# TensorE's expert loop: expert numbers kept in registers across turns and loaded in mid-turn

## The chip, the cores and the metric

One NeuronCore of one Trainium2 chip. The metric is the device time of one execution in microseconds (us); the time before is the median of three runs. TensorE does the matrix products and the transposes, VectorE, ScalarE and GpSimd the elementwise work, SyncE (SP) issues most DMAs. Each engine works off its own queue of instructions and meets the others through semaphores.

## The reference, cut to what matters

Two transformer blocks on 8 sequences of 256 tokens with 256 channels (2048 tokens). The second one ends in a mixture of experts: a router picks 4 of 32 experts for each token, and each expert is a clamped SwiGLU of inner size 128.

```python
def _clamped_swiglu(x, wg, wu, wd):
    g = jnp.clip(x @ wg.T, -ALPHA, ALPHA)
    u = jnp.clip(x @ wu.T, -ALPHA, ALPHA)
    return jax.nn.silu(g) * u @ wd.T
...
_, idx = jax.lax.top_k(scores + expert_bias, K)
...
probs = jnp.zeros((T, E), flat.dtype).at[jnp.arange(T)[:, None], idx].set(topv)
```

The result adds the experts' outputs, weighted by probs, and one shared expert to the token. Everything before that (two attentions, a gated low-rank step, the router) is untouched by the change.

## The kernel before

The kernel scatters each token's row to DRAM four times, once into the rows of each of its experts (L900), and then works through blocks of 128 rows, each block of a single expert. How many blocks there are depends on the data; here there are 80. VectorE works out, for each block, its first row (start_i), its expert (eb_i, 96 integers in one partition of SBUF) and the number of groups of four blocks (trips_i, here 20), and raises blocks_ready (L1932 to L1943).

A block goes through these steps:
- SP loads its rows from DRAM into one of four buffers (load_block, L742).
- TensorE transposes them (turn_block, L1634: two products of 128 columns), ScalarE copies the transpose to SBUF (copy_xbT, L1182).
- TensorE multiplies by the gate and up weights of the block's expert (gate_up, L1645: two products of 256 columns in float32, four records in the trace). All experts' weights lie in SBUF, and which slice is read is set by a register.
- VectorE clips (clip, L2158), ScalarE takes a tanh (L1187), VectorE multiplies (product L2163, hidden L2171).
- TensorE transposes the hidden row block (turn_hidden, L1652), ScalarE copies it (copy_hidT, L1199).
- TensorE multiplies by the down weights of the same expert (down, L1656), ScalarE copies the result (store_y, L1193), and GpSimd scatters it to DRAM by token and rank (L936). ScalarE's copy waits until the scatter of the block four before it has landed.

The order on TensorE is written out by hand as a pipeline in steps. Step s is turn_block(s) and gate_up(s - 1), together start_step, then down(s - 3) and turn_hidden(s - 2), together finish_step. Steps 0 to 7 stand in the program one after the other (s in range(8)); then a loop with a count known only at run time, Fori(2, trips - 1), does four steps per turn (four_blocks, here 17 turns), a last pass of four_blocks stands behind it, and a tail of single steps ends it. A turn begins with finish_step of its first step and ends with start_step of the next turn's first step. ScalarE (Fori from 2), VectorE (Fori from LEADING = 10; the turns before stand one after the other in its program) and SP have loops of their own over the same groups of four.

Before, experts_of loads eight expert numbers from eb_i into eight fresh registers of TensorE: once ahead of step 0, at the head of each turn and of the last pass, and once in the tail, between the last turn_hidden of four_blocks and the tail's gate_up. TensorE reads the loop count (block_trips, L538) behind step 8's start, just ahead of the loop.

Within the loop, a value that a semaphore is to reach depends on the turn, so it is computed in a register first, as is the address of a weight slice. The waits of gate_up (xbT_copied) and down (hidT_copied) stand on the register computation of that address; those of turn_block and turn_hidden stand on the products themselves. The value cache of the builder is off, so these computations stand again ahead of each use. All of them and the loads of registers stand on TensorE's queue in program order with the products; the profile shows no row for them.

Of the kernel before, what the change touches and what calls it, by code (L numbers as in the profile page):

```python
# [39 lines left out]
EXPERTS, INNER, TOPK = 32, 128, 4  # L40
# [191 lines left out]
def two_block_kernel(nc, x_in, wqkv0, wproj, bproj, wffn, debias, wdown, center, slope,  # L232
                     wqkv1, bq1, bk1, bv1, router, ebias, wexp_in, out):
    ctx = ExitStack()
    with ctx:
        def sb(name, shape, dt=F32):
            return ctx.enter_context(nc.sbuf_tensor(name, shape, dt))
# [97 lines left out]
        work = cut(exps, 0, TILES * TOPK * EXPERTS, "p (t k e) -> p t k e", t=TILES, k=TOPK)  # L335
        SMALL = ONE_AT + (EXPERTS - 2) * EW
        most = max(size for _, size in BATCHES) * QT * EXPERTS
        lg, soft, ex, ln = (cut(arena, SMALL + i * most, most, tile_expert, t=most // EXPERTS) for i in range(4))
        sbi = cut(arena, SMALL + 2 * most, most, tile_expert, t=most // EXPERTS)
# [69 lines left out]
        eb_i = sb("eb_i", [1, BLOCKS], I32)  # L409
# [128 lines left out]
        def block_trips(eng):  # L538

            eng.wait_ge(blocks_ready, 1)  # L540
            return eng.value_load(trips_i[0:1, 1:2], min_val=0, max_val=BLOCKS // 4 - FEWEST) + FEWEST
# [695 lines left out]
        def _(pe):  # L1237
# [392 lines left out]
            def turn_block(i, q):  # L1630
                p = q % 2
                pe.wait_ge(xb_loaded[q], (i + 1) * 16)
                for k in range(KD):
                    ins = pe.transpose(bank[p][:, k * P:(k + 1) * P], xb[:, q, k * P:(k + 1) * P], ident[:, :])  # L1634
                ins.then_inc(xb_turned, 1)

            def experts_of(first):
                return nc.values_load_multi_w_load_instructions(
                    eb_i[0:1, bass.ds(first, 8)], engines=[mybir.EngineType.PE], min_val=0, max_val=EXPERTS - 1,
                    skip_runtime_bounds_check_because="the vector engine clamps every entry to the last expert")[1]  # L1640

            def gate_up(b, e, p):
                pe.wait_ge(xbT_copied, b + 1)
                for k in range(KD):
                    ins = pe.matmul(bank[2 + p][:, 0:2 * INNER], xbT[:, p, k, :],  # L1645
                                    experts[:, bass.ds(e * EW + k * 2 * INNER, 2 * INNER)],
                                    start=(k == 0), stop=(k == KD - 1))
                ins.then_inc(gu_ready, 1)

            def turn_hidden(b, p):  # L1650
                pe.wait_ge(hid_ready, b + 1)
                pe.transpose(bank[4 + p][:, 0:P], hid[:, p, :], ident[:, :]).then_inc(hid_turned, 1)  # L1652

            def down(b, e, p):
                pe.wait_ge(hidT_copied, b + 1)
                pe.matmul(bank[6 + p][:, 0:D], hidT[:, p, :], experts[:, bass.ds(e * EW + 2 * KD * INNER, D)],  # L1656
                          start=True, stop=True).then_inc(y_ready, 1)

            def finish_step(s, e, n, p, first=8):
                if first >= 3:  # L1660
                    down(s - 3, e[n - 3], 1 - p)
                if first >= 2:
                    turn_hidden(s - 2, p)

            def start_step(s, i, e, n, q, first=8):
                turn_block(i, q)
                if first >= 1:
                    gate_up(s - 1, e[n - 1], 1 - q % 2)

            def four_blocks(i, more):  # L1670

                e = experts_of(4 * i - 4)
                finish_step(4 * i, e, 4, 0)
                for j in range(1, 4):
                    start_step(4 * i + j, i, e, 4 + j, j)
                    finish_step(4 * i + j, e, 4 + j, j % 2)
                if more:
                    start_step(4 * i + 4, i + 1, e, 8, 0)

            e = experts_of(0)  # L1680
            for s in range(8):
                start_step(s, s // 4, e, s, s % 4, s)
                finish_step(s, e, s, s % 2, s)
            start_step(8, 2, e, 8, 0)
            trips = block_trips(pe)
            with pe.Fori(2, trips - 1) as i:
                four_blocks(i, True)
            four_blocks(trips - 1, False)
            end = trips * 4
            e = experts_of(end - 8)  # L1690
            gate_up(end - 1, e[7], 1)
            finish_step(end, e, 8, 0)
            turn_hidden(end - 1, 1)
            down(end - 2, e[6], 0)
            down(end - 1, e[7], 1)

            pe.wait_ge(gu_clipped, end)
            for i, t in enumerate(PE_TILES):
# [11 lines left out]
        def _(dve):  # L1710
# [243 lines left out]
            def pair(n, b, k):  # L1954
                count = b * len(PAIRS[n]) + k
                src = pair_bank[count % 2]
                dve.wait_ge(unit_ready[n], count + 1)
                (qt, h0, nh, nk), (_, h1, _, _) = PAIRS[n][k]
                if n == 0:
                    out = mx[b % 2][:, :, h0:h0 + nh]  # L1960
                    ins = dve.tensor_reduce(out, src.rearrange("p (q h k) -> p q h k", q=QT, k=nk), AX.X, ALU.max)  # L1961
                else:
                    out = mx[b % 2][:, qt, h0:h0 + 2 * nh]
                    ins = dve.tensor_reduce(out, src.rearrange("p (h k) -> p h k", k=nk), AX.X, ALU.max)  # L1964
                ins.then_inc(unit_done[n], 1)
                if k == len(PAIRS[n]) - 1:
                    dve.wait_ge(unit_done[n], count + 1)
                    if b:
                        dve.wait_ge(negT_ready[n], b)
                    step(n, dve.tensor_scalar(neg[:, :, 0, :], mx[b % 2][:, :, :], -1.0, None, ALU.mult))  # L1970
                    dve.scalar_tensor_tensor(out=neg[:, :, 1, :], in0=mx[b % 2][:, :, :], scalar=-1.0, in1=neg[:, :, 0, :],
                                             op0=ALU.mult, op1=ALU.subtract).then_inc(neg_ready[n], 1)
# [326 lines left out]
```

## Time and profile before

| | |
|---|---|
| median of three runs | 647.3 us (647.13 to 647.68) |
| profiled execution | 643.75 us, of which its span is 642.0 us |
| TensorE busy / VectorE / ScalarE / GpSimd | 86% / 67% / 54% / 38% of the span |
| expert loop with its first steps and its tail | about 465 to 615 us of the span |
| gather, weighted sum and output behind it | about 611 to 642 us |

The span runs from the first to the last instruction. An operation's row gives its start, its length, the engine, the line, what it writes and reads, and in brackets how long the engine had been idle before it and what ended that: another engine's line, a DMA, or "issue", which is time in which it waited for nothing that the profile shows. PEld rows are loads of weights into TensorE; one runs beside the product ahead of it. A product in float32 passes more than once, so a group of two passes is one down, a group of four one gate_up.

### The profile page before, as it was taken

What the parts mean: (1) busy time and instruction counts of PE and PEld (TensorE: products, weight loads), DVE (VectorE), ACT (ScalarE), POOL (GpSimd) and SP (SyncE); (2) the same over time, 40 slices, a digit from 0 to 9 for tenths busy, and PEclk for the clock granted to TensorE, in tenths of its full rate; (3) what the DMA queues carried; (4) which work ended last, traced back from release to release, by engine and by line L of the source; (5) the groups of instructions that cost most, each with busy time, mean ns of one, the idle gap of its engine ahead of it and who ended that gap; (6) DMA issues with size and microseconds to landing.
All of it is one profiled execution on the core that took longest, in us unless ns stands there. A gap on an engine that the chain in (4) does not pass through costs nothing.

```text
span 642.0 us, 14151 instructions
## 1 busy us (share of the span) xinstructions
PE 550.7 (86%) x4202; PEld 393.8 (61%) x4203; DVE 432.9 (67%) x1296; ACT 349.6 (54%) x902; POOL 241.7 (38%) x341
## 2 busy tenths in 40 slices
PE   4999898999879699889997986676599999888986
PEld 2565465655469565566766754544477777767864
DVE  4568787887057885677796774345567777767855
ACT  2543477767835677356664555332156665555662
POOL 2343000000332212365535535656425554545530
PEclk9999699999999899999999898887989999999999
DMA  7599707000850007666332252262435454444599
GB/s 251 174 309 285 220 17 187 3 3 3 234 166 1 2 9 235 188 202 200 133 143 93 69 215 82 79 258 83 137 101 150 148 149 148 132 132 132 152 365 343
DMA packets 49536, 95.21 MB, mean 148 GB/s; under 512 B 8580, under 2 KB 40524, under 8 KB 46924
## 3 DMA queue, kind: packets, MB, share of 16 engines
q1 hardware_dynamic: 41804, 75.34, 37.9%
q0 software_dynamic: 7680, 19.21, 8.0%
q8 instruction: 29, 0.48, 0.3%
q14 instruction: 23, 0.19, 0.1%
HBM read 58.54 MB, written 35.59 MB: 147 GB/s over the span
## 4 chain that ended last, share of the span: by engine, by line
PE 46%; DVE 20%; issue 11%; POOL 7%; DMA 7%; ACT 6%; another core or an unknown queue 1%; DVEq 0%; SPq 0%; ACTq 0%; POOLq 0%
PE banks L1443 6%; PE banks L1399 5%; PE banks L1260 4%; PE banks L1464 4%; POOL rows_by_expert L900 4%; DVE mx L1964 4%; PE banks L1335 3%; PE banks L1645 3%; DVE mx L1961 3%; DVE attn_w L2158 2%; PE banks L1266 2%; POOL results_by_rank L936 2%; DMA arena<-results_by_rank 2%; PE banks L1470 2%; PE banks L1656 2%
## 5 line engine op out<-in xcount | busy, mean ns | idle before, releaser
L1115 ACT ACTIVATE arena<-banks 128x512 f32<-128x512 f32 (+1 forms) x256 | 130.0, 549 | 84.3 <-PE banks L1443 45.0
L936 POOL DMA_INDIRECT results_by_rank<-attn_w,goes x80 | 77.4, 967 | 85.1 <-issue 50.0
L1443 PE MATMUL banks<-arena 98*128 98x256 bf16 (+1 forms) x512 | 88.9, 268 | 14.0 <-DVE arena L2060 4.1
L1961 DVE TENSOR_REDUCE mx<-banks 128x4 f32<-128x1024 f32 x64 | 76.1, 1220 | 16.3 <-PE banks L1399 16.2
L1399 PE MATMUL banks<-arena 96*128 96x256 bf16 (+1 forms) x512 | 82.8, 266 | 4.6 <-DVE mx L1964 2.4
L900 POOL DMA_INDIRECT rows_by_expert<-arena,bpb x64 | 63.1, 987 | 58.5 <-ACT arena L1115 25.6
L1645 PE MATMUL banks<-arena,attn_w 128*128 x320 | 84.1, 386 | 0.3 <-issue 0.3
L1443 PEld LDWEIGHTS banks<-arena 98*128 98x128 bf16 x512 | 43.5, 100 | 47.5 <-ACT arena L1115 14.8
L1964 DVE TENSOR_REDUCE mx<-banks 128x4 f32<-128x1024 f32 (+1 forms) x48 | 57.5, 1221 | 20.9 <-PE banks L1403 18.1
L1399 PEld LDWEIGHTS banks<-arena 96*128 96x128 bf16 x512 | 50.4, 100 | 20.7 <-issue 5.6
L1645 PEld LDWEIGHTS banks<-arena,attn_w 128*128 128x128 f32 x320 | 55.5, 194 | 5.2 <-issue 0.8
L1656 PE MATMUL banks<-arena,attn_w 128*128 x160 | 50.1, 395 | 8.8 <-ACT attn_w L1199 5.0
L2158 DVE TENSOR_SCALAR attn_w<-banks 128x256 f32<-128x256 f32 x80 | 34.0, 424 | 30.6 <-PE banks L1645 15.4
L1187 ACT ACTIVATE attn_w<-attn_w 128x128 f32<-128x128 f32 x80 | 24.8, 310 | 51.3 <-DVE attn_w L2158 40.2
L821 POOL DMA_DIRECT2D arena<-negT x24 | 12.1, 509 | 100.5 <-ACT negT L1037 100.4
L1656 PEld LDWEIGHTS banks<-arena,attn_w 128*128 128x128 f32 x160 | 28.2, 189 | 21.4 <-issue 18.4
L1403 PE MATMUL banks<-mask_s,identb 128*128 128x128 bf16 x256 | 40.3, 221 | 0.9 <-issue 0.9
L1464 PE MATMUL banks<-arena 128*17 128x256 f32 x512 | 34.7, 389 | 1.1 <-ACT pvs L1046 1.1
L908 POOL TENSOR_SCALAR_AFFINE_SELECT arena<-arena 128x256 f32<-128x256 f32 x64 | 26.1, 418 | 22.6 <-ACT arena L1115 22.5
L1634 PE MATMUL banks<-ident,pvs 128*128 128x128 f32 x160 | 31.1, 277 | 3.7 <-DMA pvs<-rows_by_expert 3.5
L813 POOL TENSOR_TENSOR arena<-arena 128x512 bf16<-128x512 f32 x16 | 18.2, 1156 | 40.6 <-ACT arena L948 40.6
L1193 ACT ACTIVATE attn_w<-banks 128x256 f32<-128x256 f32 x80 | 31.0, 387 | 3.0 <-DMA results_by_rank<-attn_w,goes 2.7
(245 smaller groups left out, 1099.5 us busy)
## 6 DMA issues: line engine op xcount, KB each, us to landing
arena<-parts_dram SPq DMA_DIRECT2D x72, 256.0 KB, 4.1
pvs<-rows_by_expert SPq DMA_DIRECT2D x80, 130.0 KB
parts_dram<-arena SPq DMA_DIRECT2D x24, 384.0 KB, 3.1
arena<-results_by_rank SPq DMA_DIRECT2D x6, 1024.0 KB, 10.3
arena<-in SPq DMA_DIRECT2D x2, 2304.0 KB
rows_by_expert<-zero SPq DMA_DIRECT2D x1, 4160.0 KB, 23.9
arena<-in SPq DMA_DIRECT2D x2, 1920.0 KB
arena<-in SPq DMA_DIRECT2D x3, 768.0 KB
```

The source lines that it names most:

```text
L900: pool.indirect_dma_start(xs, bass.IndirectOffsetOnAxis(ap=slot[:, t, k:k + 1], axis=0), xn4[:, t, :], None).then_inc(scattered, 16)
L936: pool.indirect_dma_start(ys, bass.IndirectOffsetOnAxis(ap=goes[:, j:j + 1], axis=0), yb[j], None).then_inc(y_stored[j], 16)
L1115: act.activation(p_ring[n][:, i % P_RING, :], st_bank[RING_AT[n]["s", b, s] % 3][:, 0:P_WIDTH[n]], ACT.Exp, scale=HD ** -0.5).then_inc(exp ...
L1399: ins = pe.matmul(dst[:, a * nk:(a + 1) * nk], q_rows(n, slice(0, STACK), h0 + a, b, qt * P, P), k_rows(n, slice(0, STACK), h0 + a, b, 0, ...
L1403: ins = pe.matmul(dst[:, a * nk + nk - P:(a + 1) * nk], identb[:, :], mask_s[:, :], start=False, stop=True)
L1443: ins = pe.matmul(dst[:, at:at + SEQ - q0], keys, q_rows(n, slice(0, ROWS), s, b, q0, SEQ - q0), start=True, stop=(n == 0 or b < POOL_MASKS))
L1464: ins = pe.matmul(pv_bank[rows, col:col + SEQ], vals, p[:, kt * SEQ:(kt + 1) * SEQ], start=(kt == 0), stop=(kt == QT - 1))
L1645: ins = pe.matmul(bank[2 + p][:, 0:2 * INNER], xbT[:, p, k, :], experts[:, bass.ds(e * EW + k * 2 * INNER, 2 * INNER)], start=(k == 0), st ...
L1656: pe.matmul(bank[6 + p][:, 0:D], hidT[:, p, :], experts[:, bass.ds(e * EW + 2 * KD * INNER, D)], start=True, stop=True).then_inc(y_ready, 1)
L1961: ins = dve.tensor_reduce(out, src.rearrange("p (q h k) -> p q h k", q=QT, k=nk), AX.X, ALU.max)
L1964: ins = dve.tensor_reduce(out, src.rearrange("p (h k) -> p h k", k=nk), AX.X, ALU.max)
L2158: dve.tensor_scalar(gu[:, p, :, :].rearrange("p g i -> p (g i)"), bank[2 + p][:, 0:2 * INNER], CLAMP, -CLAMP, ALU.min, ALU.max).then_inc(g ...
```

## The change

The eight registers are allocated once, and load_chosen fills them. expert(n) makes a value of register n where it is used (snap). The loop loads them once a turn, ahead of the third start_step (j == 3), from four blocks further on, and the index n is counted from there on; the last pass and the tail use what the last turn loaded. In the straight part the numbers 0 to 7 are loaded ahead of step 0 as before, and 4 to 11 ahead of step 7. The loop count is read ahead of step 0. Nothing else differs.

```diff
-            def experts_of(first):
-                return nc.values_load_multi_w_load_instructions(
-                    eb_i[0:1, bass.ds(first, 8)], engines=[mybir.EngineType.PE], min_val=0, max_val=EXPERTS - 1,
-                    skip_runtime_bounds_check_because="the vector engine clamps every entry to the last expert")[1]
+            chosen_experts = [pe.alloc_register(f"expert{n}") for n in range(8)]
+
+            def load_chosen(first):
+
+                nc.reg_load(chosen_experts, eb_i[0:1, bass.ds(first, 8)])
+
+            def expert(n):
+                return pe.snap(chosen_experts[n], min_val=0, max_val=EXPERTS - 1)
...
             def four_blocks(i, more):
 
-                e = experts_of(4 * i - 4)
-                finish_step(4 * i, e, 4, 0)
+                finish_step(4 * i, 4, 0)
                 for j in range(1, 4):
-                    start_step(4 * i + j, i, e, 4 + j, j)
-                    finish_step(4 * i + j, e, 4 + j, j % 2)
+                    if more and j == 3:
+                        load_chosen(4 * i)
+                    n = j if more and j == 3 else 4 + j
+                    start_step(4 * i + j, i, n, j)
+                    finish_step(4 * i + j, n, j % 2)
                 if more:
-                    start_step(4 * i + 4, i + 1, e, 8, 0)
-
-            e = experts_of(0)
-            for s in range(8):
-                start_step(s, s // 4, e, s, s % 4, s)
-                finish_step(s, e, s, s % 2, s)
-            start_step(8, 2, e, 8, 0)
+                    start_step(4 * i + 4, i + 1, 4, 0)
+
+            load_chosen(0)
             trips = block_trips(pe)
+            for s in range(7):
+                start_step(s, s // 4, s, s % 4, s)
+                finish_step(s, s, s % 2, s)
+            load_chosen(4)
+            start_step(7, 1, 3, 3, 7)
+            finish_step(7, 3, 1, 7)
+            start_step(8, 2, 4, 0)
             with pe.Fori(2, trips - 1) as i:
                 four_blocks(i, True)
             four_blocks(trips - 1, False)
             end = trips * 4
-            e = experts_of(end - 8)
-            gate_up(end - 1, e[7], 1)
-            finish_step(end, e, 8, 0)
+            gate_up(end - 1, expert(7), 1)
+            finish_step(end, 8, 0)
             turn_hidden(end - 1, 1)
-            down(end - 2, e[6], 0)
-            down(end - 1, e[7], 1)
+            down(end - 2, expert(6), 0)
+            down(end - 1, expert(7), 1)
```

In start_step, finish_step and the calls the list e gives way to expert(n - 1) and expert(n - 3).

## Rows read from the trace of the kernel before

**Rows 1.** The page: TensorE's granted clock in 40 slices, in tenths.
```profile
PEclk9999699999999899999999898887989999999999
```
**Rows 2.** Groups by line, 480 to 612 us: busy, mean ns | idle before, releasers.
```profile
L1656 PE MATMUL banks<-arena,attn_w 128*128 x144 | 45.1, 395 | 8.8 <-ACT attn_w L1199 5.0 <-issue 3.2
```
**Rows 3.** Timeline around the head of the sixth turn: start, length, engine, line.
```profile
514.37 1.03 PE L1645 MATMUL banks<-arena,attn_w 128*128 x4
514.76 0.28 ACT L1199 ACTIVATE attn_w<-banks 128x128 f32<-128x128 f32 x1 [0.18 <-issue]
...
515.60 0.69 PE L1656 MATMUL banks<-arena,attn_w 128*128 x2 [0.20 <-issue]
...
516.13 0.27 PE L1652 MATMUL banks<-ident,attn_w 128*128 128x128 f32 x1
516.13 0.25 PEld L1634 LDWEIGHTS banks<-ident,pvs 128*128 128x128 f32 x2
...
516.35 0.73 PEld L1645 LDWEIGHTS banks<-arena,attn_w 128*128 128x128 f32 x4
516.46 1.03 PE L1645 MATMUL banks<-arena,attn_w 128*128 x4
...
517.32 0.59 PE L1656 MATMUL banks<-arena,attn_w 128*128 x2
...
517.75 0.27 PE L1652 MATMUL banks<-ident,attn_w 128*128 128x128 f32 x1
```
**Rows 4.** Timeline of TensorE: first and last head of 16, then the last pass's.
```profile
486.13 1.03 PE L1645 MATMUL banks<-arena,attn_w 128*128 x4
487.12 0.69 PE L1656 MATMUL banks<-arena,attn_w 128*128 x2
...
597.46 1.03 PE L1645 MATMUL banks<-arena,attn_w 128*128 x4
598.62 0.69 PE L1656 MATMUL banks<-arena,attn_w 128*128 x2
...
604.35 1.03 PE L1645 MATMUL banks<-arena,attn_w 128*128 x4
...
605.41 0.69 PE L1656 MATMUL banks<-arena,attn_w 128*128 x2
```
**Rows 5.** Timeline of the tail, where the old kernel loads expert numbers behind L1652.
```profile
609.80 0.38 ACT L1182 ACTIVATE attn_w<-banks 128x256 f32<-128x256 f32 x1
...
610.82 0.27 PE L1652 MATMUL banks<-ident,attn_w 128*128 128x128 f32 x1
...
611.39 0.73 PEld L1645 LDWEIGHTS banks<-arena,attn_w 128*128 128x128 f32 x4 [0.65 <-issue]
```
**Rows 6.** Timeline: VectorE after reading its loop count, and down behind it.
```profile
537.96 0.42 DVE L2158 TENSOR_SCALAR attn_w<-banks 128x256 f32<-128x256 f32 x1 [1.08 <-issue]
...
539.04 0.69 PE L1656 MATMUL banks<-arena,attn_w 128*128 x2 [0.60 <-ACT attn_w L1199]
```
**Rows 7.** Timeline of the first turn's head: ScalarE's copy and down's weights.
```profile
479.36 0.28 ACT L1199 ACTIVATE attn_w<-banks 128x128 f32<-128x128 f32 x1 [0.79 <-issue]
...
479.91 0.30 PEld L1656 LDWEIGHTS banks<-arena,attn_w 128*128 128x128 f32 x2 [0.92 <-issue]
```
**Rows 8.** Timeline: one of two long waits of ScalarE, and down's weights behind it.
```profile
550.56 0.28 ACT L1199 ACTIVATE attn_w<-banks 128x128 f32<-128x128 f32 x1 [1.59 <-remote]
...
550.98 0.30 PEld L1656 LDWEIGHTS banks<-arena,attn_w 128*128 128x128 f32 x2 [1.69 <-issue]
```
**Rows 9.** Timeline behind a head in VectorE's own loop: clip, hidden, TensorE's weights.
```profile
560.26 0.42 DVE L2158 TENSOR_SCALAR attn_w<-banks 128x256 f32<-128x256 f32 x1 [0.34 <-issue]
...
561.36 0.29 DVE L2171 SCALAR_TENSOR_TENSOR attn_w<-attn_w 128x128 f32<-128x128 f32 x1
...
561.93 0.14 PEld L1652 LDWEIGHTS banks<-ident,attn_w 128*128 128x128 f32 x1
```

More of the change, by code:

```diff
@@ L1657, in down, with finish_step, start_step @@
                           start=True, stop=True).then_inc(y_ready, 1)
-            def finish_step(s, e, n, p, first=8):
+            def finish_step(s, n, p, first=8):
                 if first >= 3:
-                    down(s - 3, e[n - 3], 1 - p)
+                    down(s - 3, expert(n - 3), 1 - p)
                 if first >= 2:
                     turn_hidden(s - 2, p)
-            def start_step(s, i, e, n, q, first=8):
+            def start_step(s, i, n, q, first=8):
                 turn_block(i, q)
                 if first >= 1:
-                    gate_up(s - 1, e[n - 1], 1 - q % 2)
+                    gate_up(s - 1, expert(n - 1), 1 - q % 2)
             def four_blocks(i, more):
-                e = experts_of(4 * i - 4)
-                finish_step(4 * i, e, 4, 0)
+                finish_step(4 * i, 4, 0)
                 for j in range(1, 4):
-                    start_step(4 * i + j, i, e, 4 + j, j)
-                    finish_step(4 * i + j, e, 4 + j, j % 2)
-                if more:
-                    start_step(4 * i + 4, i + 1, e, 8, 0)
-            e = experts_of(0)
-            for s in range(8):
-                start_step(s, s // 4, e, s, s % 4, s)
-                finish_step(s, e, s, s % 2, s)
-            start_step(8, 2, e, 8, 0)
-            trips = block_trips(pe)
+                    if more and j == 3:
[3 more added lines that the diff above has]
+                    finish_step(4 * i + j, n, j % 2)
+                if more:
+                    start_step(4 * i + 4, i + 1, 4, 0)
+            load_chosen(0)
+            trips = block_trips(pe)
+            for s in range(7):
[5 more added lines that the diff above has]
+            start_step(8, 2, 4, 0)
             with pe.Fori(2, trips - 1) as i:
```

## The prediction

> **What bounds the kernel now.** I read the page first: the clock row stays at 9 in the slices of the expert loop [rows 1], so no stall there is a matter of TensorE's clock. Then the costliest groups of the loop's stretch: L1656, the down product, is the only TensorE group with much idle time ahead of it, 8.8 us, 5.0 of it put down to ScalarE and 3.2 to "issue", which is TensorE's own queue [rows 2]. The timeline of one turn of the loop shows where. Inside a turn, down starts 0.86 us after the gate-and-up product starts, and the transpose behind it 0.43 us after down: TensorE has no gap and is the bound. At the head of a turn the same two distances are 1.23 and 0.53 us [rows 3]. So a head loses 0.37 + 0.10 us. There are 16 heads behind a taken branch; the first has a distance of 0.99, the last of 1.16, all lie between 0.99 and 1.40, and the mean is 1.23 [rows 4], so 0.46 us each. The head of the last pass, which is reached by falling out of the loop, loses 0.20 + 0.10.
>
> **What a load costs elsewhere.** The tail is the row that decides this case. There the old kernel loads eight expert numbers behind turn_hidden, exactly where the new one will load inside the turn, and no branch is near. Inside a turn the weights for turn_block begin at the moment when the L1652 product begins, and those of gate_up 0.22 us later [rows 3]. In the tail L1652 begins at 610.82 and the next weights only at 611.39, put down to "issue"; ScalarE's copy that gate_up needs was done at 610.18 [rows 5]. The load with two register computations (the value to wait for, the weights' address) has cost 0.57 us in a straight line. So most of the head's loss is the load itself, and it is not hidden by being away from the branch.
>
> **Removed.** Of the 16 heads, the one at 536.55 brings nothing: down of the next step waits 0.60 us for ScalarE and, through it, for VectorE, which reads its own loop count there [rows 6]. 15 x 0.46 = 6.9. The head of the first turn: ScalarE reads its loop count too and ends its hidT copy at 479.64; down's weights begin at 479.91 [rows 7], and the shortest distance between the two that I find is 0.14 [rows 8], so reading TensorE's count earlier frees 0.13. The last pass 0.30, the tail 0.57. Together 7.9 us.
>
> **Added.** (1) A load per turn, 17 of them, ahead of turn_block in the third start_step. One register computation fewer than in the tail stands behind it. Four such computations and the products between them fit into the 0.75 us from 515.60, where down's product begins at a head, to 516.35, where gate_up's weights begin [rows 3], so one costs between 0 and 0.19; I take 0.07, and the load stalls TensorE by 0.50. Two of the 17 fall into steps where down then waits for ScalarE, which waits 1.5 to 1.6 us for a stored block [rows 8]; those are absorbed. 15 x 0.50 = 7.5. The lower bound of one is 0.35: if the load held up only its user, turn_block would go ahead and gate_up would come at 0.57 instead of 0.22. The upper bound is 0.65: behind the load the queue has no lead, and gate_up's two computations and the copying of the expert number must fit into 0.22 us; at up to 0.12 each they overrun by 0.15.
> (2) The new load in the straight part, with constants to wait for: 0.35 by the same row less two more computations, half of it under ScalarE's late copy that follows [rows 7]: 0.2; bounds 0 and 0.5.
> (3) **What the heads' stall covered.** Branch and load were late together with two others. ScalarE's hidT copy at the head begins late by its own loop and ends at 515.04 [rows 3]; with the 0.14, down could begin at 515.18, and with the 0.10 of a broken stream this is 0.05 behind the 515.23 of a step without a head. 16 x 0.05 = 0.8, bounds 0 and 2.
> VectorE's clip at the head is late too, 0.34 us of "issue", in the turns from 537 on, where VectorE runs its own loop. Its hidden product ended at 561.65, 0.28 before TensorE loaded it as weights [rows 9], and this lead is there only because the head had stalled TensorE by 0.46. Without that stall the lead is -0.18, and turn_hidden waits. I take 0.17 in 7 turns (9, less two behind a long ScalarE wait): 1.2, bounds 0 and 2.
> (4) The reading of the loop count ahead of the first block lies under the wait for the first gathered block; nothing. The copies of expert numbers elsewhere lie under gate_up's products, since the queue is ahead there. No DMA moves, and nothing is put ahead of SP's or GpSimd's queue; both follow TensorE's pace.
> Sum: 7.5 + 0.2 + 0.8 + 1.2 - 7.9 = **+1.8 us**. The profiled execution took 643.75 us (span 642.0), so it would become 645.5; the median of the runs is 647.3, 3.5 higher, and on it the change gives 649.1. The end of the kernel waits for the last blocks, so what the loop gains or loses moves the end one for one.
>
> **The rivals.**
> A, the sum above: 649.1, by itself 648.0 to 650.2 (0.43 to 0.57 for a load). Chance 0.43.
> B, the load holds up only its user: 15 x 0.35 = 5.3, so -0.4 and 646.9; without the terms of (3) down to 644.9. For it: nothing in turn_block needs the loaded numbers. Against it: turn_block's waiting value is computed in a register behind the load, on the same queue, and the tail cannot tell, since its next product needs the load. Chance 0.25.
> C, the load drags gate_up too, 0.65 each: 9.8 + 2.2 - 7.9 = +4.1, 651.4. Chance 0.14.
> D, the other side: TensorE's queue is far enough ahead in mid-turn that the load lies wholly under products already queued. Then only (3) is added: 2.0 - 7.9 = -5.9, 641.4. It decides if the queue's lead ahead of turn_block is at least as long as the load. Against it: at the tail down, the transpose and the step before were as densely packed as in mid-turn, and the load showed. For it: heads vary from 0.99 to 1.40, so a load's time or its cover varies. Chance 0.12. The Trainium skill, Advanced Engine Details and Errata, in its section Sequencer and Instruction Queues, says that other engine instructions can be read and queued while the sequencer's own code runs, and that TensorE's queue holds 64; taken by itself it would make this rival the forecast. The tail's row does not agree with it: 0.57 us of idle time with everything needed at hand.
> E, the change doesn't do what it says: the heads' gaps are the loop's turn and not the load, so they stay, and the loads come on top: 7.5 + 0.2 - 1.0 = +6.7, 654.0. Against it: the last pass loses 0.30 without a taken branch and the tail 0.57 without a loop [rows 4, 5]. Chance 0.06.
>
> **How the numbers follow.** The likeliest is A, 649.1. Leaving out D and E (0.18) the range runs from B's lower end to C's: 645.0 to 651.8. A difference of 0.2%, 1.3 us, is about what a measurement of this kernel can tell from no change. Faster by more: D and a third of B, 0.20. Within it: most of the rest of B and a quarter of A, 0.29. Slower: the rest of A, C and E, 0.51.
>
> **What would show it.** In the changed kernel the distance from gate_up to down at the heads should fall from 1.23 to about 0.9, and a new gap, put down to "issue", should stand ahead of turn_block's weights in the third start of each turn, 0.35 to 0.65 long, or ahead of gate_up in B. In the tail L1652 should be followed by gate_up within 0.2. From 540 on turn_hidden in the turn's second step should wait for VectorE. If the new gap is under 0.2 in most turns, the tail's row was the wrong measure and D is right; if the heads stay at 1.2, E is.

## The result, and the profile of the changed kernel

Before 647.5 us, after 653.6 us (medians of 26 runs each); ratio 1.0086, 95% interval 1.0064 to 1.0109, some 5.6 us slower. In a later set of runs it was 1.0118 (1.0077 to 1.0160). The ratios leave out the few runs in the slower of the program's two states; the medians hold all runs. The profiled execution took 651.54 us, span 649.8 us, against 643.75 and 642.0 before: 7.8 us more. From the first turn_block to the last down the loop took 149.46 us before (464.86 to 614.32) and takes 156.60 us now (465.39 to 621.99), so 7.1 of the 7.8 us lie in it.

In the changed file turn_block is L1634, gate_up L1649, turn_hidden L1656 and down L1660; VectorE's clip is L2166, ScalarE's lines have not moved. First the groups of the whole loop, 465 to 625 us, which answer to [rows 2] (line, operation, count | busy, mean ns of one | idle before it and what ended that):

```profile
L1660 PE MATMUL banks<-arena,attn_w 128*128 x160 | 50.9, 400 | 6.9 <-ACT attn_w L1199 5.5 <-issue 1.3
L1634 PE MATMUL banks<-ident,pvs 128*128 128x128 f32 x160 | 32.9, 289 | 6.8 <-issue 3.5 <-DMA pvs<-rows_by_expert 3.1
L1656 PE MATMUL banks<-ident,attn_w 128*128 128x128 f32 x80 | 22.2, 278 | 1.4 <-DVE attn_w L2179 1.4
```

Ahead of down the idle time that was put down to "issue" has gone from 3.2 to 1.3 us; ahead of turn_block it has come up from 0.2 to 3.5. The load has moved, and the gap with it. TensorE's timeline of one late turn, from the gate_up ahead of the head to the load, answers to [rows 3, 4]:

```profile
597.46 1.03 PE L1649 MATMUL banks<-arena,attn_w 128*128 x4
598.33 0.64 PE L1660 MATMUL banks<-arena,attn_w 128*128 x2
598.80 0.27 PE L1656 MATMUL banks<-ident,attn_w 128*128 128x128 f32 x1
598.91 0.38 PE L1634 MATMUL banks<-ident,pvs 128*128 128x128 f32 x2
599.13 1.03 PE L1649 MATMUL banks<-arena,attn_w 128*128 x4
...
600.89 1.03 PE L1649 MATMUL banks<-arena,attn_w 128*128 x4
601.76 0.59 PE L1660 MATMUL banks<-arena,attn_w 128*128 x2
602.19 0.27 PE L1656 MATMUL banks<-ident,attn_w 128*128 128x128 f32 x1
602.82 0.43 PE L1634 MATMUL banks<-ident,pvs 128*128 128x128 f32 x2 [0.35 <-issue]
603.09 1.11 PE L1649 MATMUL banks<-arena,attn_w 128*128 x4
```

At the head down comes 0.87 us behind gate_up (597.46 to 598.33), where [rows 3] had 1.23; the mean of the 16 heads behind a taken branch is 0.89, where it was 1.23. At the load turn_block comes 0.63 us behind turn_hidden (602.19 to 602.82), where an undisturbed step has 0.11 (598.80 to 598.91). In an early turn, while VectorE's steps still stand one after the other, the same place loses less: 0.23 us from turn_hidden to turn_block (530.23 to 530.46).

```profile
529.80 0.59 PE L1660 MATMUL banks<-arena,attn_w 128*128 x2
530.23 0.27 PE L1656 MATMUL banks<-ident,attn_w 128*128 128x128 f32 x1
530.46 0.43 PE L1634 MATMUL banks<-ident,pvs 128*128 128x128 f32 x2
```

In the tail, the place of [rows 5], nothing is left of the old gap: gate_up follows turn_hidden after 0.11 us.

```profile
618.17 0.59 PE L1660 MATMUL banks<-arena,attn_w 128*128 x2
618.61 0.27 PE L1656 MATMUL banks<-ident,attn_w 128*128 128x128 f32 x1
618.72 1.03 PE L1649 MATMUL banks<-arena,attn_w 128*128 x4
```

So each place looks as the change meant it to, and yet the loop is longer. The experiments ask what a load costs at each place, and what the heads' gaps were worth.

### The profile page after: what moved, and what is told of

Same layout as the page of the kernel before. It is cut to its first block, busy times and chain, and to the rows that moved or that the text cites. A ratio compares the mean times of both kernels' runs of the same rounds, so it can differ in the third digit from the quotient of the medians.

```text
span 649.8 us, 14161 instructions
## 1 busy us (share of the span) xinstructions
PE 556.2 (86%) x4202; PEld 393.7 (61%) x4203; DVE 432.1 (67%) x1296; ACT 349.9 (54%) x902; POOL 243.1 (37%) x341
## 4 chain that ended last, share of the span: by engine, by line
PE 49%; DVE 18%; issue 9%; POOL 7%; DMA 7%; ACT 6%; another core or an unknown queue 3%; SPq 0%; POOLq 0%; ACTq 0%; DVEq 0%
PE banks L1649 8%; PE banks L1443 5%; PE banks L1399 4%; PE banks L1260 4%; DVE mx L1972 4%; PE banks L1660 4%; PE banks L1464 4%; PE banks L1335 3%; DVE mx L1969 3%; POOL results_by_rank L936 3%; POOL rows_by_expert L900 3%; PE banks L1634 2%; DMA arena<-negT 2%; PE banks L1266 2%
## 5 line engine op out<-in xcount | busy, mean ns | idle before, releaser
L1115 ACT ACTIVATE arena<-banks 128x512 f32<-128x512 f32 (+1 forms) x256 | 129.7, 549 | 84.9 <-PE banks L1443 45.7
L1649 PE MATMUL banks<-arena,attn_w 128*128 x320 | 87.0, 396 | 0.1
L1399 PE MATMUL banks<-arena 96*128 96x256 bf16 (+1 forms) x512 | 81.1, 262 | 5.5 <-DVE mx L1969 2.5
L1399 PEld LDWEIGHTS banks<-arena 96*128 96x128 bf16 x512 | 49.6, 98 | 20.5 <-issue 5.6
L1649 PEld LDWEIGHTS banks<-arena,attn_w 128*128 128x128 f32 x320 | 56.3, 196 | 6.3 <-issue 0.7
L2166 DVE TENSOR_SCALAR attn_w<-banks 128x256 f32<-128x256 f32 x80 | 34.0, 425 | 37.2 <-PE banks L1649 26.1
L1660 PE MATMUL banks<-arena,attn_w 128*128 x160 | 50.9, 400 | 6.9 <-ACT attn_w L1199 5.5
L1660 PEld LDWEIGHTS banks<-arena,attn_w 128*128 128x128 f32 x160 | 27.6, 191 | 19.2 <-issue 16.6
L1634 PE MATMUL banks<-ident,pvs 128*128 128x128 f32 x160 | 32.9, 289 | 6.8 <-issue 3.5
## 6 DMA issues: line engine op xcount, KB each, us to landing
rows_by_expert<-zero SPq DMA_DIRECT2D x1, 4160.0 KB, 23.3
```

What stands on the lines that cost most here:

```text
L1115: act.activation(p_ring[n][:, i % P_RING, :], st_bank[RING_AT[n]["s", b, s] % 3][:, 0:P_WIDTH[n]], ACT.Exp, scale=HD ** -0.5).then_inc(exp ...
L1399: ins = pe.matmul(dst[:, a * nk:(a + 1) * nk], q_rows(n, slice(0, STACK), h0 + a, b, qt * P, P), k_rows(n, slice(0, STACK), h0 + a, b, 0, ...
```

## The experiments

Two stretches are compared in every kernel, by the starts of gate_up in TensorE's timeline: from block 11 to block 55, counted from 0 (11 turns, the **early** stretch, mostly before VectorE's own loop) and from block 63 to block 75 (3 turns, the **late** one). Undisturbed steps [rows 3] would make a turn of 6.5 us, so 71.5 and 19.5 us. Where two numbers stand, the kernel ran twice, in different sets. A stretch is read from one profile; two profiles of one kernel differ by up to 1.6 us in the early one, and the kernel before has only one. TensorE's granted clock was 1.00 in both stretches of every kernel in the table.

| kernel | early, us | late, us | time against before |
|---|---|---|---|
| before | 79.6 | 20.8 | 1 |
| load at the head, kept registers | 80.3, 80.7 | 21.5, 21.3 | 1.0010 (0.9975 to 1.0046), 1.0029 (0.9997 to 1.0061) |
| no load in the loop | 81.6, 82.9 | 20.5, 20.2 | 1.0024 (0.9994 to 1.0054), 1.0048 (1.0018 to 1.0077) |
| load between gate_up and down | 82.2, 83.8 | 20.5, 20.7 | 1.0090 (1.0056 to 1.0125), 1.0069 (1.0040 to 1.0098) |
| load ahead of turn_block (the change) | 84.8, 84.9 | 22.1, 22.1 | 1.0086 (1.0064 to 1.0109), 1.0118 (1.0077 to 1.0160) |
| load between turn_block and gate_up | 83.8 | 23.3 | 1.0102 (1.0065 to 1.0139) |
| no scatter: load at the head | 76.3 | 20.7 | 0.9833 (0.9793 to 0.9873) |
| no scatter: no load | 74.1 | 20.2 | 0.9845 (0.9804 to 0.9887) |
| no scatter: between gate_up and down | 74.8 | 20.2 | 0.9834 (0.9794 to 0.9874) |
| no scatter: ahead of turn_block | 78.4 | 22.1 | 0.9981 (0.9945 to 1.0016) |

**The place of the load.** The changed kernel, with the load put elsewhere or left out (e1 also leaves out the load ahead of step 7, e2 and e3 move it alike):

```diff
 e1: four_blocks, ahead of the first finish_step
+                load_chosen(4 * i - 4)
 e2: between start_step and finish_step of j == 3
 e3: between turn_block and gate_up of j == 3
 e4: in four_blocks
-                    if more and j == 3:
-                        load_chosen(4 * i)
```

> Kept registers and the early count reading stay; the load stands at the turn's head again, so only the move is undone. T1 (the place of the load sets its price): the time is that of the kernel before less the tail's load, 646 to 648 us, ratio 0.996 to 1.002, and down starts 1.2 us behind gate_up at the heads. T2 (copying the numbers out of the kept registers costs about 0.1 us a step): 652 to 655 us, and the gaps stand at every use of a number.

> The load moves from ahead of turn_block to between gate_up and down of the same step, so that gate_up's four products are queued ahead of it. T1 (the load costs what TensorE's queue is not ahead at that spot, and behind turn_hidden's wait it is least ahead): the gap falls from 0.65 us in late turns to 0.2 or 0.3, the heads stay clean, 647 to 650 us. T3 (the load costs its 0.5 us wherever it stands, the loss lies in stored blocks): 652 to 655 us, a gap of 0.4 to 0.6 ahead of down.

> The load stands between turn_block and gate_up. T1: turn_block is short (0.2 us), so the queue has barely more lead than in the changed kernel; the gap moves ahead of gate_up and is 0.4 to 0.6 in late turns, 651 to 654 us. Rival (only the wait ahead of turn_block, which is computed behind the load, makes it dear): the gap falls under 0.3 us and the time to 647 to 650 us.

> No load inside the loop: the experts of later blocks are those of the first eight blocks' registers, so the choice of experts is left out; the amount of work is the same. T1 (the loads of late turns cost 0.65, of early ones 0.2 us): 15 loads go, 6 to 8 us off the changed kernel, 645 to 648 us, if the time they free is not given back. T3 (stored blocks and ScalarE's waits set the end, the load's time is given back there): 651 to 654 us, longer waits of down for ScalarE in place of the gaps.

Times: 648.7 (head), 653.9 (behind gate_up), 654.6 (ahead of gate_up) and 650.6 us (none), beside 647.8 us before. The copies of kept numbers cost nothing that shows, so T2 falls. e2 took the time that T3 gave, but without T3's gap. In the late stretch the order is that of T1: against none the load costs under 0.2 us a turn behind gate_up, 0.5 to 0.6 ahead of turn_block and 0.9 to 1.0 ahead of gate_up. T1's times missed for e2 and e4: with no load in the loop the kernel isn't faster than before. The early stretch is where the time goes; it is longer without the load than with it at the head.

To see more of the head's price, the load was written there twice:

> The load at the head, and there a second time. If the first load is free because other engines turn their own loops at the same place and need 0.4 us there, the second finds nothing left to hide under: 15 heads x 0.3 to 0.5 us, 4.5 to 7.5 us over the kernel with one, 653 to 656 us, and heads of 1.6 us from gate_up to down. If the heads' gaps are slack that a slower pace elsewhere (stored blocks) leaves over, it costs under 2 us.

The built program holds only one load at the head, as nothing reads the first, and the heads' distance is 1.31 us on the mean, against 1.30 with one load. So this run tells nothing of a second one: it is another sample of the load at the head (648.8 us). The other repeats, for second profiles:

> The kernel with the load between gate_up and down, once more, for a second profile: its first loop took 151.5 us from the first block's transposes to the last down, 2 us more than the kernel before, yet its time was 6 us longer, and its loop began 6 us later. If the loop is what lengthens it, this profile shows a loop of 153 to 157 us; if the time is lost ahead of the loop, it begins at 469 to 473 us again.

> The kernel without load in the loop, with the real scatters, once more, for a second profile (the choice of experts is left out): if the scatters give back what the missing loads gain, the time is again that of the kernel before within 3 us, and early turns are 7.0 to 7.5 us on average with stops of ScalarE of over 1 us. If the first run was a poor sample: 641 to 645 us against 647 for the kernel before.

> The changed kernel once more, beside the one without load: 3 to 6 us slower than it, and a second profile with the gap ahead of turn_block of 0.1 to 0.2 us in early turns and 0.35 to 0.65 us in late ones.

The loops took 154.1, 153.3 and 155.9 us. For the load behind gate_up it is the loop (466.93 to 621.04) that lengthens; its early stretch was 83.8 us. For the load-free kernel "no faster than before" holds, and the changed one keeps its distance to it, 1.0118 against 1.0048.

**The scatters.** What else the early turns wait for shows in the load-free kernel's second profile. Its timeline of TensorE, ScalarE and VectorE in an early turn:

```profile
508.96 1.03 PE L1649 MATMUL banks<-arena,attn_w 128*128 x4
509.08 0.26 ACT L1199 ACTIVATE attn_w<-banks 128x128 f32<-128x128 f32 x1
...
510.87 0.39 ACT L1182 ACTIVATE attn_w<-banks 128x256 f32<-128x256 f32 x1 [1.53 <-PE banks L1634]
510.98 0.42 DVE L2164 TENSOR_SCALAR attn_w<-banks 128x256 f32<-128x256 f32 x1 [1.16 <-PE banks L1649]
...
511.41 0.69 PE L1649 MATMUL banks<-arena,attn_w 128*128 x2 [0.66 <-ACT attn_w L1182]
```

and GpSimd's around it:

```profile
506.57 0.96 POOL L936 DMA_INDIRECT results_by_rank<-attn_w,goes  x1 [2.27 <-DVE goes L2195]
507.83 0.96 POOL L936 DMA_INDIRECT results_by_rank<-attn_w,goes  x1 [0.30 <-issue]
509.10 0.96 POOL L936 DMA_INDIRECT results_by_rank<-attn_w,goes  x1 [0.30 <-issue]
512.36 0.96 POOL L936 DMA_INDIRECT results_by_rank<-attn_w,goes  x1 [2.30 <-DVE goes L2195]
```

gate_up ends at 509.99, but VectorE's clip starts only at 510.98; the transposes that ScalarE copies at 510.87 were done near 509.1. By the program the clip waits for gate_up alone and the copy for those transposes alone, neither for a stored block. Both engines stand still for over a microsecond, together. It comes every three blocks from 493 to 517 here (at 493 shorter, 0.73 us on VectorE), each time behind three scatters that start 1.26 to 1.66 us apart, and the engines go on when the third one's packets begin to move (at 510.8, where the scatters' DMA queue has none from 510.2 on). The trace shows no code being loaded meanwhile: no packet of an instruction queue moves between 504 and 531, where four stops lie. In such a cycle three blocks take 5.8 us, where three steps without a gap take 4.9. The four kernels without scatters put the question:

```diff
-                    pool.indirect_dma_start(ys, bass.IndirectOffsetOnAxis(ap=goes[:, j:j + 1], axis=0),
-                                            yb[j], None).then_inc(y_stored[j], 16)
+                    pool.memset(yb[j][0:1, 0:1], 0.0).then_inc(y_stored[j], 16)
...
-            rows = ys[k * TOKENS:(k + 1) * TOKENS, :].rearrange("(p t) d -> p t d", t=TILES)
+            rows = x_in[:, :].rearrange("(p t) d -> p t d", t=TILES)
```

> As the kernel with the load at the head (kept registers), but GpSimd's scatter of a finished block is left out: a one-element memset raises the same semaphore at once, and the final sums read the input in place of the results. T4 (what the heads' gaps covered is the way of a stored block: scatter, landing, and the four buffers that ScalarE waits for): with it gone the load at the head is the only thing in the way, turns of 6.9 us from the first to the last, no wait of down over 0.6 us. T5 (it is ScalarE's and VectorE's own order that keeps pace): turns stay as they are with the scatter, 6.9 to 7.1 us with single ones of 7.5 to 9.

> The same without any load in the loop (the choice of experts and the scatter are left out). T4: turns of 6.5 to 6.6 us everywhere, 5 to 7 us faster than the kernel with the load at the head and no scatter, since nothing else is left to cover the loads. T5: turns of 6.7 to 7.5 us as with the scatter, and the same time as the kernel with the load at the head and no scatter, within 2 us.

> The changed kernel without GpSimd's scatter (its semaphore is raised at once, the final sums read the input). T1 (the load ahead of turn_block stalls TensorE by itself): a gap of 0.35 to 0.65 us ahead of turn_block in every turn, early ones too, 15 x 0.5 = 7 us over the kernel with no load and no scatter: 643 to 646 us, turns of 7.1 to 7.3 us. T6 (the load costs mainly because it makes ScalarE and the stored blocks fall out of step): 637 to 640 us.

> The kernel with the load between gate_up and down, without the scatter. T1: the load lies under gate_up's products but for 0.1 to 0.2 us: 637 to 640 us, turns of 6.6 to 6.9 us. If the load stalls TensorE's queue as much behind gate_up: 643 to 646 us.

Measured: 637.3, 637.2, 642.9 and 633.8 us, the first two in one set, the others in another. The stops are gone, but for the one at block 40, where VectorE reads its loop count. Undisturbed early turns without a load take 6.55 us, late ones 6.73. The load behind gate_up leaves both as they are (6.55 and 6.7), at the head it adds 0.2 to 0.3 to an early one and under 0.2 to a late one, and ahead of turn_block 0.25 to an early one (6.80) and 0.63 to a late one (7.36). One late turn with the load ahead of turn_block, TensorE's timeline (lines are one lower in this file):

```profile
580.23 0.43 PE L1633 MATMUL banks<-ident,pvs 128*128 128x128 f32 x2 [0.36 <-issue]
580.50 1.11 PE L1648 MATMUL banks<-arena,attn_w 128*128 x4
581.44 0.59 PE L1659 MATMUL banks<-arena,attn_w 128*128 x2
```

and one with the load between gate_up and down, where those 0.36 us are absent and down is 0.97 us behind gate_up:

```profile
576.68 1.03 PE L1648 MATMUL banks<-arena,attn_w 128*128 x4
577.65 0.69 PE L1659 MATMUL banks<-arena,attn_w 128*128 x2
578.18 0.27 PE L1655 MATMUL banks<-ident,attn_w 128*128 128x128 f32 x1
```

From block 9, behind ScalarE's late first turn, to block 79 the four take 120.53 (head), 117.57 (none), 125.14 (ahead of turn_block) and 117.94 us (behind gate_up): the load costs 3.0 us at the head, 7.6 ahead of turn_block, 0.4 behind gate_up. T4 is right that turns without load and scatter are near 6.5 us; it missed in that the head's load is worth 3 us there and not 5 to 7. And these 3 us stand in one profile of each kernel: the whole times, 637.3 and 637.2 us over four runs each, are the same, as T5 had it, with intervals of about 2.5 us to either side.

**Waiting for a stored block, or the scatters themselves?** Here the scatters send a constant tile to rows that nobody reads, so that no engine but GpSimd has to wait for one to land (e11, e13); in e12 ScalarE and VectorE wait for it as before. None has a load in the loop.

```diff
-                    pool.indirect_dma_start(ys, bass.IndirectOffsetOnAxis(ap=goes[:, j:j + 1], axis=0),
-                                            yb[j], None).then_inc(y_stored[j], 16)
+                    pool.wait_ge(y_stored[j], landed)
...
+                    pool.indirect_dma_start(ys, bass.IndirectOffsetOnAxis(ap=fixed[:, j:j + 1], axis=0),
+                                            experts[:, 0:D], None).then_inc(y_stored[j], 16)
 e11, e13: store_y and find_rows
-                    act.wait_ge(y_stored[q], stored)
-                    dve.wait_ge(y_stored[q], stored)
```

> No load in the loop, and the scatters are issued as before, but from a constant tile to rows that nobody reads, so that neither ScalarE nor VectorE waits for one to land (GpSimd itself waits for the scatter of the same buffer one turn earlier); the choice of experts and the results of the blocks are left out. If it is the wait for a stored block that holds ScalarE and VectorE: the time of the kernel with no scatter, 636 to 639 us, and no stop of ScalarE of over 1 us. If it is the scatters' issue and traffic that hold them: 647 to 651 us and the same stops.

> As the kernel without load whose scatters go from a constant tile to rows nobody reads, but ScalarE's and VectorE's waits for the scatter of four blocks before stand again (the choice of experts and the blocks' results are left out). If the waits make the early stops: stops of ScalarE of over 1 us in the first ten turns, early turns of 7.0 to 7.5 us on average, 2 to 6 us slower than the same without the waits. If not (traffic, or rows spread over DRAM): early turns of 6.7 us as there, and the same time within 2 us.

> The kernel without load and without waits for landed scatters, once more: if its late stops are its own, one or more stops of 2 to 3 us after block 44 stand here too and the time is 640 to 650 us; if they belonged to a disturbed run, late turns are 6.6 to 6.8 us and the time 637 to 641 us.

The first took 638 to 657 us, median 648.5, ratio 0.9977 (0.9936 to 1.0018), which is why it was run again. In one set it then stood at 654.9 us, ratio 1.0148 (1.0106 to 1.0191), and the one with the waits at 650.4 us, 1.0087 (1.0052 to 1.0121). So the one without the waits spreads widely. ScalarE's and VectorE's timelines of e13 show the joint stop though neither waits for a scatter to land:

```profile
502.65 0.38 ACT L1197 ACTIVATE attn_w<-banks 128x256 f32<-128x256 f32 x1 [1.12 <-remote]
502.75 0.42 DVE L2177 TENSOR_SCALAR attn_w<-banks 128x256 f32<-128x256 f32 x1 [1.15 <-PE banks L1662]
```

The turn from block 47 took 10.7 us in both profiles without the waits. Part of that is TensorE's clock: in e13 it stood idle for 2.24 us there, and from 561 to 563 the granted clock was 0.50, its level of 1.2 GHz, so that one gate_up took 1.91 us. This turn apart, an early turn took 6.8 us in e11, 7.2 in e13 and 7.3 with the waits (e12): the two profiles of one kernel differ too much to say what the waits add. But in e13 a stop comes again every three blocks from block 62 to 77. So the wait for a stored block isn't needed to stop the engines; scatters at work are enough. That the real scatters do it in the same way follows from the runs without them, not from these.

**Scatters kept apart.** If it is their bunching, a pause behind each should help:

```diff
                     pool.wait_ge(yb_copied, done)
+                    pool.wait_ge(paused, done)
...
                                             yb[j], None).then_inc(y_stored[j], 16)
+                    pool.memset(pause[:, :], 0.0).then_inc(paused, 1)
```

> The kernel with the load between gate_up and down, and GpSimd sets a small tile to zero behind each scatter and waits for that, so that two scatters start about 1.6 us apart at the least instead of 1.26. If the stops come from scatters issued one upon the other (three starts 1.26 us apart ahead of each stop in the early turns): the early stops go, early turns of 6.6 to 6.9 us, 640 to 645 us and faster than the kernel before. If the spacing is not what matters, 650 to 656 us.

> The kernel before with the same pause behind each scatter. Its scatters are 1.6 to 1.9 us apart in early turns already; only where GpSimd catches up behind a long stop (starts 1.26 us apart in blocks 50 to 53) does the pause change anything. If bunched scatters cause the stops: the same time or up to 3 us faster. If not: 0 to 3 us slower.

> No load in the loop (the choice of experts is left out), with the pause behind each scatter. If bunched scatters cause the stops: 638 to 644 us, early turns of 6.6 us, no cycle of three blocks and a stop. If not: 648 to 653 us as without the pause.

They took 660.5, 661.2 and 658.9 us, all some 2% slower than before. GpSimd's timeline of the last says why the test failed:

```profile
509.45 0.96 POOL L940 DMA_INDIRECT results_by_rank<-attn_w,goes  x1 [0.86 <-issue]
510.41 0.14 POOL L942 MEMSET pause<- 128x32 f32 x1
511.41 0.97 POOL L940 DMA_INDIRECT results_by_rank<-attn_w,goes  x1 [0.86 <-issue]
512.38 0.14 POOL L942 MEMSET pause<- 128x32 f32 x1
```

The memset and the wait put the scatters 1.96 us apart, not 1.6, more than a step of TensorE. So GpSimd sets the pace: early stretches of 84.2 to 84.7 us and late ones of 23.6 to 24.2 us, wherever the load stood. Whether bunching is the cause stays open, and so does why the engines stop at all. None of the kernels that do the whole computation came out faster than the kernel before.

## Why the prediction was wrong

**Slower was right, 649.1 was not.** The text expected +1.8 us, at most 651.8; the median is 653.6. Taken step by step:

- **The tail's load** and its removal: right in place. turn_hidden to gate_up is 0.11 us now, forecast within 0.2. From block 77's gate_up to block 79's it is 3.12 us in place of 3.51, so 0.4 of the 0.57.
- **The heads' distance** from gate_up to down: forecast 0.9, it is 0.89 on the mean. So rival E falls, although its 654.0 lies next to the measured time: that is chance.
- **The step that failed is what the heads' closing gains.** The prediction removed 15 x 0.46 = 6.9 us and gave 2.0 back for what the gaps had covered, 4.9 net. Without scatters the net is 3.0 in the loop (120.53 to 117.57), about 2 us less; the heads are shorter there, 1.14 us on the mean in place of 1.23. With the scatters it is nothing: 1.0024 and 1.0048 without the loads, 1.0010 and 1.0029 with them at the head, on the whole 1 us the other way, with intervals of about 2 us to either side. The gain is given back in stops of ScalarE and VectorE that only kernels with scatters have. They stand in the kernel before too [rows 8]; the text read them there as ScalarE's waits for stored blocks, though the copy in that row, copy_hidT, waits for TensorE only, and took them as given. There are more of them with the heads closed: the load-free kernel gains 0.3 to 0.6 us in the late stretch against the kernel before, whose stop at block 62 lies just ahead of that stretch, and loses 2.0 to 3.3 in the early one. That faster turns bring them on fits this, but was not tested by itself.
- **TensorE as the bound** holds with nothing else in the way (turns of 6.55 against 6.5 us). In the early turns with scatters it doesn't: there the load-free kernel needs 7.4 to 7.5 us a turn.
- **(1) The load in mid-turn**, 15 x 0.50 = 7.5 us: 7.6 in the loop without scatters, so the sum fits, by two errors that cancel: no turn costs 0.50. Late ones lose 0.63, near the upper bound of C (0.65; gate_up and down trail by a little, as C had it); early ones 0.25, below the lower bound. In the full kernel 4.0 and 4.5 us of it show (0.62% and 0.70% between the changed and the load-free kernel); the rest presumably falls into the stops. Whether VectorE's own loop makes the load dearer was not isolated; the two come together at block 40.
- **Rival B** falls with the same rows: turn_block, which needs none of the numbers, is what waits. The small terms, 0.13 at the first head and 0.2 for the load ahead of step 7, are too small to be told apart in these runs.
- **(3) What others are late by.** 0.05 in early turns is what the load-free, scatter-free kernel shows over 6.5 us; late ones show 0.23 for the 0.17 + 0.05 expected. It stands elsewhere than forecast: not ahead of turn_hidden, which has 1.4 us of idle time in the whole loop against 1.0 before, but at down, whose ScalarE copy is late (5.5 us of idle time in the whole loop against 5.0).
- **Rival D** fails ahead of turn_block and comes true one place further on. Between gate_up and down 17 loads cost 0.4 us together where no scatter disturbs: 117.94 against 117.57 us. There gate_up's passes stand ahead of it, 1.03 us of work that waits for nothing more; that this is why the load is hidden there is the likeliest reading, not a tested one. The Trainium skill, Advanced Engine Details and Errata, Sequencer and Instruction Queues, says that other instructions can be read and queued while the sequencer's code runs. The load behind gate_up agrees with that; the one ahead of 602.82, behind a transpose that needs VectorE, showed with 0.35 us of idle time. Why the load behind gate_up is slower than none in the full kernel, 1.0069 and 1.0090 against 1.0024 and 1.0048, stays open; only the early stretch differs.

Put together, with the sum's own terms: the heads' -4.9 became about +1 (no load against the load at the head), the loads' 7.5 became 4.0 to 4.5, and the rest, forecast at -0.8, came out at +0.6 to +1.9 (the load at the head against the kernel before; it has the tail's gain and isn't faster). These are differences of the measured ratios, so they add up to the 5.6 and 7.6 us of the two sets by construction and prove nothing further. The forecast came as close as it did because two misses of opposite sign met: heads that gained nothing, and loads that cost less in the full kernel than priced.

## What to carry to other kernels

A gap on the busiest engine is worth its length only if nothing else would take its place: count what the other engines and the DMAs need in a turn before booking a stall as gain, and look for rare long stops in the old profile, as there may be more of them in a faster loop. Where a register load must stand in a stream of products, try it behind the longest run of products that is already free to go, not behind an instruction that waits; here that was cheapest without the scatters, while with them the load at the head stayed the cheapest (1.0010 and 1.0029). To price such places, take the disturbing traffic out of the kernel once, and compare turn by turn.

## What the runs showed that was not expected

- Scatters issued by GpSimd cost the loop 4.0 to 4.4 us in the early stretch with the load at the head, and 7.5 to 8.8 us without a load. In the stops shown, ScalarE and VectorE stand still together for 1.1 to 1.5 us, also when neither waits for a scatter to land.
- A short memset (0.14 us) with a wait on its own semaphore lengthened GpSimd's cycle from 1.26 to 1.96 us: the idle time ahead of the next scatter went from 0.30 to 0.86.
- One and the same load of eight registers cost a late turn next to nothing (behind gate_up), 0.2 (at the head, without scatters), 0.5 to 0.6 (ahead of turn_block) or 0.9 to 1.0 us (ahead of gate_up).
